# Picking the source tile of edge logits: a penalty matmul and a maximum in place of masks and a sum

## The edit

The masks go. A second one-hot, of hi, is multiplied by a table `other` that holds 0 where the tile is the row's and -1e30 elsewhere, and this matmul is added to the same PSUM; a maximum over the tiles, straight from PSUM, takes the place of the masked products and their sum. Twelve of 16 slots go this way and four by gather. The source one-hots are made by VectorE with `is_equal`, one chunk ahead, instead of by two passes of ScalarE. The hi numbers are written out as bf16 rows and loaded broadcast as the lo numbers are; their transposed f32 copy `hiE` goes.

```diff
@@ -122,6 +122,7 @@
         tile_d = dram("tile_d", [U], I32)
         dlb_d = dram("dlb_d", [U, GE], BF16)
         lob_d = dram("lob_d", [U, GE], BF16)
+        hib_d = dram("hib_d", [U, GE], BF16)
         row_d = dram("row_d", [10, U])
         car_d = dram("car_d", [9, U])
 
@@ -134,7 +135,6 @@
         srcE = sb(edges, "srcE", [P, TU], I32)
         dlE = sb(edges, "dlE", [P, TU])
         trow = sb(edges, "trow", [1, U + 8], I32)
-        hiE = sb(edges, "hiE", [P, TU])
         trow0 = sb(edges, "trow0", [1, U], I32)
         x9E = sb(edges, "x9E", [P, TU, 9])
 
@@ -367,17 +367,19 @@
                 loR = sb(c, "loR", [CP, NC, GE], I32)
                 loRb = sb(c, "loRb", [CP, NC, GE], BF16)
                 dlRb = sb(c, "dlRb", [CP, NC, GE], BF16)
+                hiRb = sb(c, "hiRb", [CP, NC, GE], BF16)
                 rows_f, rows_b, rows_out, lo_steps = sem("rows_f"), sem("rows_b"), sem("rows_outB"), sem("lo_steps")
 
                 with nc.Block() as block:
                     @block.sync
                     def _(sp):
-                        sp.wait_ge(rows_b, 2)
+                        sp.wait_ge(rows_b, 3)
                         for q in range(NC):
                             units = slice(q * CP, (q + 1) * CP)
                             sp.dma_start(dlb_d[units, :], dlRb[:, q]).then_inc(rows_out, 16)
                             sp.dma_start(lob_d[units, :], loRb[:, q]).then_inc(rows_out, 16)
-                        sp.wait_ge(rows_out, 32 * NC)
+                            sp.dma_start(hib_d[units, :], hiRb[:, q]).then_inc(rows_out, 16)
+                        sp.wait_ge(rows_out, 48 * NC)
 
                     @block.vector
                     def _(dve):
@@ -395,8 +397,8 @@
                         dve.wait_ge(rows_b, 2)
                         nc.vector.tensor_scalar(loR[:], srcRi, 7, None, ALU.arith_shift_right).then_inc(lo_steps, 1)
                         dve.wait_ge(lo_steps, 2)
-                        nc.vector.tensor_copy(hiR, loR[:]).then_inc(lo_steps, 1)
-                        dve.wait_ge(lo_steps, 3)
+                        nc.vector.tensor_copy(hiRb[:], loR[:]).then_inc(rows_b, 1)
+                        dve.wait_ge(rows_b, 3)
 
 
         def rows_to_edges(pairs, tag, zero=()):
@@ -443,7 +445,7 @@
 
 
             S, CU = 2, 8
-            CT, VT = 2 * CU, 10
+            CT, VT = 2 * CU, 12
             CHUNKS = U // CU
             W = NT * H
             with ExitStack() as c:
@@ -454,11 +456,13 @@
                 nepcol = sb(c, "nepcol", [P, 1])
                 hidx = sb(c, "hidx", [P, NT, H], I32)
                 hrow = sb(c, "hrow", [P, W])
+                other = sb(c, "other", [P, W], BF16)
                 dlb = sb(c, "dlb", [P, S, CT * P], BF16)
                 lob = sb(c, "lob", [P, S, VT * P], BF16)
+                hib = sb(c, "hib", [P, S, VT * P], BF16)
+                hiT = sb(c, "hiT", [P, S, VT * P], BF16)
                 dstT = sb(c, "dstT", [P, S, CT * P], BF16)
                 loT = sb(c, "loT", [P, S, VT * P], BF16)
-                sel = sb(c, "sel", [P, VT, NT, H])
                 ix = sb(c, "ixC", [P, S, CT - VT], I32)
                 gs = sb(c, "gs", [P, S, CT - VT, H])
                 psV = ps(c, "psV", [P, VT // 2, D])
@@ -467,7 +471,7 @@
                 rows_in, ix_in, onehots = sems("rows_inC", S), sems("ix_inC", S), sems("onehots", S)
                 dst_rows_in, dst_onehots, column_ready = sems("dst_rows_in", S), sems("dst_onehots", S), sem("column_ready")
                 picked, selected, dst_picked, dst_kept = sems("picked", VT // 2), sems("selected", VT // 2), sems("dst_picked", S), sems("dst_kept", S)
-                sel_read, gathered, kept, passed = sem("sel_read"), sems("gathered", S), sems("kept", S), sem("passedC")
+                gathered, kept, passed = sems("gathered", S), sems("kept", S), sem("passedC")
 
                 with nc.Block() as block:
                     @block.sync
@@ -477,7 +481,9 @@
                             units = bass.ds((n * S + s) * CU, CU)
                             sp.dma_start(dlb[:, s], dlb_d[units, :].rearrange("u e -> (u e)").partition_broadcast(P)).then_inc(dst_rows_in[s], 16)
                             units = bass.ds((n * S + s) * CU, VT // 2)
+                            reused(sp, onehots[s], n * 2, n)
                             sp.dma_start(lob[:, s], lob_d[units, :].rearrange("u e -> (u e)").partition_broadcast(P)).then_inc(rows_in[s], 16)
+                            sp.dma_start(hib[:, s], hib_d[units, :].rearrange("u e -> (u e)").partition_broadcast(P)).then_inc(rows_in[s], 16)
                             reused(sp, gathered[s], n * (16 * (CT - VT)), n)
                             sp.dma_start(ix[:, s], srcE[:, bass.ds((n * S + s) * CT + VT, CT - VT)]).then_inc(ix_in[s], 16)
                         pipeline(sp, S, CHUNKS, [(0, load)])
@@ -509,6 +515,7 @@
                         link(nc.vector.tensor_copy(pcol[:], pidx[:]))
                         nc.vector.tensor_scalar_mul(nepcol[:], pcol[:], -1.0).then_inc(column_ready, 1)
                         link(nc.vector.tensor_copy(hrow[:], hidx[:].rearrange("p t h -> p (t h)")))
+                        link(nc.vector.tensor_scalar(other[:], hrow[:], pcol[:, 0:1], -BIG, ALU.not_equal, ALU.mult))
 
                         link(nc.vector.tensor_copy(t3[:, :, 0], aN[:]))
                         link(nc.vector.tensor_tensor(left[:, 0], aN[:], t3[:, :, 0], ALU.subtract))
@@ -516,26 +523,28 @@
                         link(nc.vector.tensor_tensor(left[:, 1], left[:, 0], t3[:, :, 1], ALU.subtract))
                         nc.vector.tensor_copy(t3[:, :, 2], left[:, 1]).then_inc(table_ready, 1)
 
+                        def onehot(n, s):
+                            dve.wait_ge(rows_in[s], n * 32 + 32)
+                            if not isinstance(n, int) or n:
+                                for m in range(VT // 2):
+                                    dve.wait_ge(picked[m], (n - 1) * S + s + 1)
+                            nc.vector.tensor_scalar(loT[:, s], lob[:, s], pcol[:, 0:1], None, ALU.is_equal).then_inc(onehots[s], 1)
+                            nc.vector.tensor_scalar(hiT[:, s], hib[:, s], pcol[:, 0:1], None, ALU.is_equal).then_inc(onehots[s], 1)
+
                         def select(n, s):
                             chunk = n * S + s
-                            if not (isinstance(chunk, int) and chunk == 0):
-                                dve.wait_ge(sel_read, chunk)
-                            for v in range(VT):
-                                if v % 2 == 0:
-                                    dve.wait_ge(picked[v // 2], chunk + 1)
-                                nc.vector.scalar_tensor_tensor(sel[:, v].rearrange("p t h -> p (t h)"), hrow[:], hiE[:, bass.ds(chunk * CT + v, 1)],
-                                                               psV[:, v // 2, (v % 2) * W:(v % 2 + 1) * W], ALU.is_equal, ALU.mult
-                                                               ).then_inc(selected[v // 2], 1)
                             for m in range(VT // 2):
-                                dve.wait_ge(selected[m], chunk * 2 + 2)
-                            nc.vector.tensor_reduce(aE[:, bass.ds(chunk * CT, VT), 0:H], sel[:].rearrange("p v t h -> p v h t"), AX_X,
-                                                    ALU.add).then_inc(sel_read, 1)
+                                dve.wait_ge(picked[m], chunk + 1)
+                                nc.vector.tensor_reduce(aE[:, bass.ds(chunk * CT + 2 * m, 2), 0:H],
+                                                        psV[:, m, 0:2 * W].rearrange("p (v t h) -> p v h t", v=2, h=H), AX_X, ALU.max
+                                                        ).then_inc(selected[m], 1)
                             dve.wait_ge(dst_picked[s], n + 1)
                             nc.vector.tensor_reduce(aE[:, bass.ds(chunk * CT, CT), H:3 * H],
                                                     psW[:, s, 0:CT * 6 * H].rearrange("p (k s a) -> p k a s", k=CT, s=3), AX_X, ALU.add
                                                     ).then_inc(dst_kept[s], 1)
-                        pipeline(dve, S, CHUNKS, [(0, select)])
-                        dve.wait_ge(sel_read, CHUNKS)
+                        pipeline(dve, S, CHUNKS, [(0, onehot), (1, select)])
+                        for m in range(VT // 2):
+                            dve.wait_ge(selected[m], CHUNKS)
                         for s in range(S):
                             dve.wait_ge(dst_kept[s], CHUNKS // S)
 
@@ -551,10 +560,11 @@
                             pe.wait_ge(onehots[s], n * 2 + 2)
                             for v in range(VT):
                                 if v % 2 == 0 and not (isinstance(chunk, int) and chunk == 0):
-                                    pe.wait_ge(selected[v // 2], chunk * 2)
+                                    pe.wait_ge(selected[v // 2], chunk)
```

(13 more changed lines are left out.)

## The program it belongs to

```python
a_src = jnp.einsum('hno,ho->hn', xp, att_src)
a_dst = jnp.einsum('hno,ho->hn', xp, att_dst)
e = a_src[:, src] + a_dst[:, dst]
```

## Where the time went without the edit

| what | before |
|---|---|
| time, median of 3 | 3383.32 us |
| span of the profiled execution | 3376.6 us |
| PE busy | 2564.4 us (76%) |
| DVE busy | 2397.2 us (71%) |
| POOL busy | 1978.5 us (59%) |
| ACT busy | 1430.6 us (42%) |
| L526 DVE, masked product, x580 | 195.6 us |
| L531 DVE, sum over tiles, x58 | 212.5 us |
| L556 PE, source matmuls, x1740 | 251.8 us |
| L563 PE, destination matmuls, x928 | 38.3 us |
| L495 POOL, gathers, x348 | 331.5 us |
| L576 and L578 ACT, source one-hots, x58 each | 78.9 and 73.7 us |
| L580 and L582 ACT, destination one-hots, x58 each | 115.2 and 110.8 us |

### One profiled run, no edit

The page is one execution under the profiler, slowest core; times in us unless marked ns, Lnnn a source line. Parts: engine busy times, 40 slices in busy tenths (PEclk is TensorE's granted clock), DMA queues, the critical chain, the costliest instruction groups (busy, mean ns, idle before and its releaser), DMA issues. The chain is left out here.

```text
span 3376.6 us, 53332 instructions
## 1 busy us (share of the span) xinstructions
PE 2564.4 (76%) x11413; PEld 1607.4 (48%) x11414; DVE 2397.2 (71%) x7176; ACT 1430.6 (42%) x3022; POOL 1978.5 (59%) x2075
## 2 busy tenths in 40 slices
PE   6975666650499999989999896999776658999960
PEld 2435555540255555555555553455454436666640
DVE  5867999997898888888998887899641112334544
ACT  0116888830355555555555553566421112222210
POOL 5865777740377777777777774788533222223435
PEclk9996777775699999999999999999887879999985
DMA  3433444411277777777777776455467876546868
GB/s 110 133 103 109 113 113 116 117 35 1 63 207 207 208 208 208 208 208 207 207 208 207 208 208 186 159 207 209 155 171 153 152 128 196 186 129 188 257 204 283
DMA packets 383990, 563.53 MB, mean 167 GB/s; under 512 B 185139, under 2 KB 198931, under 8 KB 383922
## 3 DMA queue, kind: packets, MB, share of 16 engines
q0 software_dynamic: 106464, 300.15, 31.7%
q1 hardware_dynamic: 226100, 182.03, 21.2%
q10 hardware_dynamic: 51378, 80.82, 7.0%
HBM read 454.91 MB, written 107.96 MB: 167 GB/s over the span
## 5 line engine op out<-in xcount | busy, mean ns | idle before, releaser
L872 PE MATMUL psO<-g,onehot 128*128 128x512 f32 x1856 | 1014.1, 634 | 121.3 <-DVE g L824 75.8
L788 POOL DMA_INDIRECT g<-xp_d,ix x928 | 891.1, 960 | 284.7 <-issue 198.0
L860 ACT ACTIVATE g<-g,x 128x128 f32<-128x128 f32 x1856 | 637.7, 394 | 557.2 <-DVE dl L814 329.5
L874 PEld LDWEIGHTS psS<-x,onehot 128*128 128x128 f32 x1856 | 353.8, 191 | 445.8 <-issue 445.8
L824 DVE TENSOR_SCALAR g<-g,x 128x128 f32<-128x128 f32 x1856 | 462.4, 309 | 80.6 <-DMA g<-xp_d,ix 72.1
L495 POOL DMA_INDIRECT gs<-as_d,ixC x348 | 331.5, 953 | 111.6 <-issue 105.8
L556 PE MATMUL psV<-t,loT 128*128 128x196 bf16 x1740 | 251.8, 322 | 166.6 <-DVE sel L526 146.2
L872 PEld LDWEIGHTS psO<-g,onehot 128*128 128x128 f32 x1856 | 280.1, 191 | 144.8 <-issue 123.7
L849 DVE TENSOR_TENSOR acc<-acc,psO 128x512 f32 x464 | 314.2, 677 | 28.2 <-issue 26.5
L556 PEld LDWEIGHTS psV<-t,loT 128*128 128x128 bf16 x1740 | 207.3, 127 | 201.3 <-DVE sel L526 166.5
L1489 POOL DMA_INDIRECT xr<-xl_d,ixH x112 | 106.0, 946 | 301.1 <-issue 159.5
(11 more groups left out here) (255 smaller groups left out, 3901.5 us busy)
## 6 DMA issues: line engine op xcount, KB each, us to landing
dlb<-dlb_d SPq DMA_DIRECT2D x58, 512.0 KB
y_d<-yH ACTq DMA_DIRECT2D x112, 256.0 KB, 2.2
rec<-z_d SPq DMA_DIRECT2D x89, 256.0 KB, 6.3
lob<-lob_d SPq DMA_DIRECT2D x58, 320.0 KB
g<-xp_d,ix POOLq DMA_INDIRECT x928, 3.7
xp_d<-xp ACTq DMA_DIRECT2D x49, 256.0 KB
xpF<-xp_d SPq DMA_DIRECT2D x49, 256.0 KB, 2.7
xl_d<-xlF SPq DMA_DIRECT2D x49, 256.0 KB, 2.0
```

What stands on the lines that cost most here:

```text
L788: pool.indirect_dma_start(g[:, s, k].rearrange("p h o -> p (h o)"), None, xp_d, bass.IndirectOffsetOnAxis(ap=ix[:, s, k:k + 1], axis=0)).t ...
L860: nc.scalar.activation(g[:, s, k, h], g[:, s, k, h], ACT.Copy, scale=x9[:, s, k, h:h + 1]).then_inc(scaled_act[s], 1)
L872: nc.tensor.matmul(psO[:, s % 4], onehot[:, s, k], g[:, s, k].rearrange("p h o -> p (h o)"), start=(k == 0), stop=(k == UT - 1))
L874: last = nc.tensor.matmul(psS[:, s % 4, 0:9], onehot[:, s, k], x9[:, s, k], start=(k == 0), stop=(k == UT - 1))
```

## Forecast, written ahead of the run

The prediction took four resources (VectorE, GpSimd, TensorE, broadcast loads) to end between 5 and 6.7 us, so 6.1 us a chunk instead of 7.68: 58 x 1.58 = 92 us less, plus about 1 us from row preparation, 3290 us, range 3235 to 3350.

## Timing with the edit

The edit saved 1.6% of the run time.

The changed kernel took 3331.65 us (median; 3325.20 to 3342.14), the kernel before, on the same chip, 3383.98 us: a ratio of 0.9836, 95% interval 0.9809 to 0.9863, 52 us less.

A forecast was written before the change was run, and what follows sets the result against it.

The forecast's parts named there:

- VectorE's 5.7 us a chunk: Edge-logit loop: VectorE's need after the change, six maxima at 0.6 us, two one-hots at 0.6 to 1.0 us; range 4.9 to 7.0.
- TensorE's 4.5 to 6.0 us: Edge-logit loop: 48 wide matmuls a chunk at 94 to 126 ns each, plus 0.66 us for the destination matmuls.
- The way to slower that was named: Edge-logit loop: TensorE's granted clock falls to 0.5, chunk 10 us, kernel 3516 us; slower by over 0.2% had chance 0.05.
- the 189 ns of the forecast: Edge-logit loop: time of each of 48 wide matmuls if TensorE's granted clock falls to 0.5, 9.1 us a chunk.
- 6.1 us a chunk: Edge-logit loop: chunk time after the change, from four resources ending between 5 and 6.7 us, with handovers; 7.68 us before.
- the loads at 4.9 us: Edge-logit loop: time the broadcast loads need a chunk, grown from 0.85 to 1.31 MB, with saturation near 267 GB/s.
- The rate of 267 GB/s: Edge-logit loop: DMA engines' saturation rate, from 115 GB/s taking 0.43 of them; it sets the broadcast loads' time.
- 58 x 1.58 = 92 us less: Edge-logit loop: saving over its 58 chunks, each 1.58 us shorter; the row preparation adds about 1 us saved.

## Looking back

### Why the prediction was right, and where it was not

The forecast was 3290 us, within 3235 to 3350 us, faster with a chance of 0.93. The measured 3331.65 us lies inside, but the gain is 52 us and not 92 us.

- **The main cause of the outcome** was named rightly: the edge-logit stage fell from 455.9 to 377.9 us, because VectorE's ten masked products and the sum over them went and GpSimd has four gathers a chunk in place of six. Both halves were forecast to be needed, as the two engines were loaded alike (7.6 and 7.5 us a chunk). For the first half this is shown: with the new way of picking but ten slots by matmul and six by gather, the kernel took 1.0028 of the time before, the stage 454.6 us, and GpSimd's 7.5 us a chunk set the pace. The new split with the old way of picking was not run.
- **VectorE's 5.7 us a chunk** was too much: 4.4 us. Six maxima take 2.8 us, 0.47 us each from start to start, not 0.6; a maximum, which reads PSUM at a stride, costs 1.2 ns an element, not the 1.87 ns of the old sum from SBUF. Two one-hots take 0.53 us each from start to start, under the 0.6 to 1.0 us that were scaled from a cast. The Trainium skill, "VectorE: DVE Perf Modes", section "The perf-mode tier table (the rule you actually need)", lists `tensor_scalar` on bf16 in SBUF in the 4x mode and `tensor_reduce` in 1x alone. The trace agrees in kind: 0.40 ns an element for the one-hot (619 ns for 1536), 1.42 ns for a maximum (557 ns for 392), start-up included.
- **TensorE's 4.5 to 6.0 us** for 48 matmuls was somewhat too much: from 504.41 us to the destination matmuls at 508.52 us they took 4.1 us at a granted clock of 1.00, 86 ns each where the forecast had 94 ns. It had scaled 143 ns by a clock of 0.66, the mean of 20 us; in the two windows of 2 us in which most of these matmuls ran (286 to 290 us) the clock was 0.50 and 0.72. The averages of the granted clock over 40 to 60 us of the loop rose from 0.73 to 0.77 before to 0.91 to 0.97 after.
- **The way to slower that was named**, a lasting fall to the lower level of 0.5 and 3516 us, did not come. For a few microseconds at a time it did: after 3.25 us without a matmul TensorE started at 414.57 us, and in the window from 416 to 418 us the clock was 0.50. Four matmuls then took 0.66 us instead of 0.34 us, 165 ns each, so that the 189 ns of the forecast, scaled from the same 0.66, were too many. With four load buffers, where TensorE hardly waits, the clock was 1.00 in every window of 20 us from 300 to 560 us.
- **6.1 us a chunk** was nearly right, 6.3 us measured (57 steps from 289.1 to 649.1 us), for a reason that was for the most part not in it, so that the closeness is in part luck. The forecast had the loads at 4.9 us, three engines not far from it, and put the rest down to handover; it also said that the index load queues behind the large ones, and GpSimd does wait 84.6 us for its indices. What happens is that with two buffers the next loads are issued only when the chunk two back has given its buffers free, mostly when its gathers have landed, and the DMA engines then stand at 0.10 of their capacity for 2 us. With four buffers for the rows, the indices and the gathered numbers the kernel took 3266.22 us against 3336.23 us on the same chip, and the chunk 5.0 us. Merely moving the index load to ScalarE's queue did not help: the stage took 396.3 us, against 376.3 us with the load on SyncE on the same chip; the broadcast loads then waited for ScalarE, which itself waits for the gathers.
- **The rate of 267 GB/s**, which the forecast scaled from 115 GB/s at a share of 0.43 and took for the most that the DMA engines can do, was reached over 60 us with four buffers, but at a share of 0.87. It is no ceiling: in single windows of 2 us of the changed kernel a full share went with 254 GB/s (at 408 us) and with 404 GB/s (at 412 us), so that rate and share do not scale with each other here.
- **"58 x 1.58 = 92 us less"** (58 chunks, each 1.58 us shorter) is the step that failed, as the sum of the whole kernel. The stage gave 78 us, 14 us short, and the rest of the kernel was taken to stand still. The preparation ahead of the stage was forecast 1 us shorter and is 3.1 us longer: the first store starts 1.4 us later, behind one more cast, and there are four more stores. And the routing stage, 1700 us later and with the same code, was 20.4 us longer in the changed kernel's trace. This is half of the shortfall of 40 us, and the runs point away from the change: one and the same program took 333.8 us for this stage on one chip and 376.3 us on another, TensorE's wait for its DRAM loads there going from 108 to 140 us, and on the first of these chips four variants of the changed kernel, all with the same routing code, took from 333.8 to 353.8 us. With and without the added DRAM tensor the changed kernel took 3336.23 and 3336.28 us on one chip. There the gain against the kernel before was 66 us, where it was 52 us in the first measurement. Against that stands one number: the same tensor and its four stores, added to the kernel before, made it 13.6 us slower (1.0038, 1.0024 to 1.0051). Why the stage's DRAM loads take longer in one execution than in another was not found.

### What to carry to other kernels

When two engines are within 2% of each other, cost the next resource too, and count how deep its buffers are: a transfer rate computed from bytes holds only if the next load is issued early enough to keep the DMA engines at work. If busy shares drop on every engine at once and chunks begin to come in pairs, look at short stretches of the DMA share for idle microseconds; four buffers in place of two gave here 70 us, as much as the change itself on the same chip (66 us). Ask also what stands ahead of a load in its queue: here an index load of 2 KB that waited for the gathers stood ahead of 1.31 MB. A mean granted clock of a long stretch is not the clock of the few matmuls you scale from; read their own window. And compare stage by stage: a stage with unchanged code that moves by 20 us tells you the size of what a total can't resolve.

### What the runs showed of the hardware

- The stage that mixes 128-element scatters of 4 bytes with loads and stores of 256 KB in DRAM took 333.8 to 383.4 us over ten traces, while the logit stage of the changed kernel kept to 376.3 to 380.3 us over four traces and the last stages to 576 to 579 us over ten. In the two traces of one program the wait for its loads alone moved by 32 us.
- The DMA share was 0.10 and 0.09 in the windows at 416 and 424 us, with 2 GB/s, and 1.03 in that at 412 us, with 404 GB/s. The mean of 207 GB/s at a share of 0.71 from 360 to 420 us hid both.
- After 3.25 us without a matmul TensorE began again at 414.57 us; its granted clock was 0.86 in the window from 414 us and 0.50 in that from 416 us, where four matmuls took 0.66 us in place of 0.34 us.
- The mean granted clock over 40 to 60 us was 0.73 to 0.77 with 30 wide matmuls in 7.7 us, 0.91 to 0.97 with 48 in 6.3 us, and 1.00 with 48 in 5.0 us.
